# Five of six layer norms keep their centred rows in PSUM

**Profiler page.** One profiled execution on the slowest core, in us unless ns is written; L12 is line 12 of the kernel. 1 busy time (PEld: TensorE's weight loads), 2 busy tenths in 40 slices (PEclk: granted clock), 3 DMA queues, 4 the chain that ended last, 5 costly groups with the idle time before them and its releaser, 6 DMA issues.

```text
span 117.6 us, 4141 instructions; the slowest of 8 cores (116.1 to 117.6 us)
## 1 busy us (share of the span) xinstructions
PE 111.1 (95%) x1693; PEld 75.8 (64%) x1693; DVE 88.8 (76%) x212; ACT 81.5 (69%) x132; POOL 50.0 (43%) x70
## 2 busy tenths in 40 slices
PE   6999999899997999989999999999999999998991
PEld 4786589575564557533578746766577776776780
DVE  3257734899899999999999899999988416045682
ACT  4148357894473789993986898787679899965450
POOL 8910098999089699899950000000007000001011
PEclk9999999999999999999999999999999999999999
DMA  3999940089101920008355200000000000000001
GB/s 90 151 267 324 290 174 3 14 329 268 42 6 35 277 85 6 0 28 262 108 165 167 71 0 6 0 6 6 0 0 8 6 0 6 8 0 0 6 0 45
DMA packets 3813, 9.57 MB, mean 81 GB/s; under 512 B 593, under 2 KB 1489, under 8 KB 3794
## 3 DMA queue, kind: packets, MB, share of 16 engines
q1 hardware_dynamic: 3794, 9.30, 26.6%
HBM read 4.56 MB, written 0.13 MB: 40 GB/s over the span
## 4 chain that ended last, share of the span: by engine, by line
issue 49%; PE 27%; POOL 17%; DVE 4%; POOLq 1%; ACT 1%
POOL k_stack L399 5%; POOL k_hl L434 4%; PE psum L611 3%; PE psum L754 3%; PE psum L739 2%; PE psum L719 2%; PE psum L725 2%; DVE mx L976 2%; POOL c_hl L426 2%; PE psum L625 2%; PE psum L642 2%; POOL q_diag L456 2%; PE psum L649 2%; PE psum L669 1%; PE psum L658 1%
## 5 line engine op out<-in xcount | busy, mean ns | idle before, releaser
L976 DVE TENSOR_REDUCE mx<-psum 128x1 f32<-128x500 f32 x84 | 51.7, 671 | 1.7 <-PE psum L754 1.3
L525 ACT ACTIVATE shared<-psum 125x896 f32<-125x896 f32 x48 | 41.4, 920 | 5.7 <-PE psum L783 5.5
L420 POOL TENSOR_TENSOR rstd<-mv,minus_half 128x1 f32<-128x1 f32 x6 | 3.4, 570 | 53.6 <-DVE mv L874 53.6
L754 PE MATMUL psum<-k_hl,q_max 64*128 64x500 f16 (+1 forms) x84 | 23.8, 379 | 1.7 <-DVE mx L976 0.7
L800 PE MATMUL psum<-shared,v_ext 125*32 125x112 f32 x576 | 19.6, 263 | 0.0
L783 PE MATMUL psum<-q_diag,k_stack 64*128 64x112 f16 x384 | 17.6, 211 | 0.1
L800 PEld LDWEIGHTS psum<-shared,v_ext 125*32 125x32 f32 x576 | 13.3, 109 | 4.0 <-issue 2.7
L783 PEld LDWEIGHTS psum<-q_diag,k_stack 64*128 64x128 f16 x384 | 11.8, 94 | 5.9 <-issue 3.7
L434 POOL TENSOR_TENSOR k_hl<-k,k_hl 128x500 f16<-128x500 f32 x12 | 13.9, 1162 | 1.2 <-ACT k L506 1.1
L754 PEld LDWEIGHTS psum<-k_hl,q_max 64*128 64x128 f16 (+1 forms) x84 | 6.5, 93 | 11.0 <-DVE mx L976 5.4
L499 ACT ACTIVATE k_hl<-psum,weights_b 128x500 f16<-128x500 f32 x12 | 8.1, 679 | 6.5 <-PE psum L725 4.2
(11 more groups left out here) (157 smaller groups left out, 170.2 us busy)
## 6 DMA issues: line engine op xcount, KB each, us to landing
k_stack<-k_hl SPq DMA_DIRECT2D x24, 187.5 KB, 3.0
c_in<-ctx SPq DMA_DIRECT2D x2, 750.0 KB, 7.1
c_in<-ctx SPq DMA_DIRECT2D x3, 250.0 KB, 6.2
c_hl<-ctx SPq DMA_DIRECT2D x1, 750.0 KB, 11.0
weights_d<-pack_d SPq DMA_DIRECT2D x1, 576.5 KB, 11.7
weights_a<-pack_a SPq DMA_DIRECT2D x1, 328.0 KB, 3.3
weights_c<-pack_c SPq DMA_DIRECT2D x1, 270.0 KB, 7.0
weights_b<-pack_b SPq DMA_DIRECT2D x1, 192.5 KB, 5.0
```

The lines of the kernel that those rows point to most:

```text
L525: nc.scalar.activation(probs[0:KP, n % PBUF, :].rearrange("p (h c) -> p h c", h=2), psum[0:KP, pair:pair + 2, 0:HQ // 2], ACT.Exp, scale=SCALE
L754: nc.tensor.matmul(bank[:, 0:CH], q_max[b][part, first:first + P], k_hl[b][part, 0, c * CH:(c + 1) * CH], start=True, stop=True).then_inc( ...
L976: dve.tensor_reduce(mx[:, b, r * KC + c:r * KC + c + 1], ring_bank(step)[:, 0:CH], AX.X, ALU.max).then_inc(mx_done, 1)
```

**Old kernel.**

| of the kernel before | |
|---|---|
| time, median of 3 runs | 119.17 us (119.08 to 119.31) |
| time of the profiled execution | 119.38 us |
| its span on the slowest core | 117.6 us (cores: 116.1 to 117.6) |
| granted TensorE clock | 1.000 on all cores |
| PE busy | 111.1 us (95%) |
| VectorE (DVE) busy | 88.8 us (76%), 212 instructions |
| ScalarE (ACT) busy | 81.5 us (69%) |
| GpSimd (POOL) busy | 50.0 us (43%) |
| row maxima, DVE line 976 | 84 instructions, 51.7 us, 671 ns each; 1.7 us idle before them |
| DVE busy in 34.0 to 42.0 us | 7.97 of 8.00 us |
| DVE busy in 60.0 to 70.0 us | 9.01 of 10.00 us |
| DVE busy in 80.0 to 90.7 us | 10.18 of 10.70 us |
| DVE busy in 90.7 to 104.0 us | 4.07 of 13.30 us |

**Task.**

```python
def _layernorm(x, axis=-1, eps=1e-05):
    m = jnp.mean(x, axis=axis, keepdims=True)
    v = jnp.var(x, axis=axis, keepdims=True)
    return (x - m) / jnp.sqrt(v + eps)
# x: (32, 56, 128), ctx: (32, 1500, 128), 16 heads of 8, feed-forward width 512
x = _layernorm(x + linear_attention(x))            # feature maps of 32, elu + 1
x = _layernorm(x + cross_attention(x, ctx, ctx))   # softmax over 1500 keys
x = _layernorm(x + ffn(x))                         # W1, a sine term, relu, W2
```

**Patch.** The centred rows are written back over their source, and `apply` reads them from there. `to_norm(n)` is the PSUM bank of norm n for n in (0, 1, 3, 4, 5), and `before_ln[:, n, :]` in SBUF for n = 2, so norm 2 computes as before.

```diff
 def statistics(n):
     ...
                     dve.wait_ge(ln_var[n], 1)
-                    dve.tensor_scalar(before_ln[:, n, :], to_norm(n), mv[:, n, 0:1], None, ALU.subtract).then_inc(ln_centred[n], 1)
+                    dve.tensor_scalar(to_norm(n), to_norm(n), mv[:, n, 0:1], None, ALU.subtract).then_inc(ln_centred[n], 1)
 ...
                     if kind == "apply":
                         k = at[0]
                         dve.wait_ge(ln_rstd[k], 1)
                         dve.wait_ge(ln_centred[k], 1)
-                        dve.tensor_scalar(after_ln[:, k, :], before_ln[:, k, :], rstd[:, k:k + 1], None, ALU.mult).then_inc(ln_done[k], 1)
+                        dve.tensor_scalar(after_ln[:, k, :], to_norm(k), rstd[:, k:k + 1], None, ALU.mult).then_inc(ln_done[k], 1)
```

**After the run.** Faster: a run takes 0.71% less time than it did.

The changed kernel takes 118.53 us, the median of five runs (118.07 to 118.59), against 119.28 us for the kernel before on the same chip (five runs, 119.08 to 119.31). The ratio is 0.9929, 95% interval 0.9914 to 0.9945: 0.75 us less by the medians, 0.85 us by the ratio (0.0071 x 119.28). The profiled execution took 118.07 us.

What follows compares the result with a forecast made beforehand. The prediction took VectorE as the limit from 34 to 42 us (busy 7.97 of 8.00 us). It summed -0.84 + 0.23 = -0.6 us, took 0.5 us, and forecast 118.7 us, range 118.2 to 119.3 us.

Steps and rivals of the forecast that it cites:

- The mechanism: At `apply.1`, 34 to 42 us: a GpSimd operation on SBUF stalls it; a PSUM source saves 1.19 - 0.35 = 0.84 us.
- One premise: GpSimd does not hold VectorE instructions reading PSUM: the centring takes 350 ns each of five times, also beside GpSimd work.
- The dearer applies: `apply.0`, `apply.3`, `apply.4` and `apply.5` each take 0.064 us more from PSUM, together 0.2 to 0.25 us.
- The loss on the way: 60 to 90 us: other engines limit too, the last entry's maxima may move less; gain taken as 0.5, not 0.6 us.
- Writing the centred rows to PSUM: At the centring: its PSUM output costs nothing, since `apply` waits 0.28 us longer for GpSimd's power anyway.
- The way to slower: Saving absorbed between 60 and 90 us, or stall passed to VectorE's next SBUF-to-SBUF operation: 119.4 us; slower by over 0.2%: 0.12.

**Why the prediction was right.**

The prediction was 118.7 us in a range of 118.2 to 119.3; 118.53 us was measured, against 119.28 for the kernel before. The mechanism was the one that it named. Two of its terms were too large, a cost of 0.23 us that was 0.14 and a loss of 0.1 us that did not come, and both erred the same way, so the gain was 0.75 us where 0.5 had been forecast.

**The main cause** is a wait of VectorE for GpSimd. In the kernel before, the apply of norm 1, a tensor_scalar of VectorE from SBUF to SBUF, begins at 34.41 us, 0.02 us after a GpSimd subtraction in SBUF, and takes 1.19 us where the same instruction elsewhere takes 0.286. With its source in PSUM it takes 0.34 us beside the same subtraction, and the next row maximum starts 1.11 - 0.26 = 0.85 us earlier. With norm 1 alone changed the kernel took 118.45 us against 119.35 (ratio 0.9913, 0.9884 to 0.9943); with norm 1 alone put back and all others left changed it took 119.32 us (ratio 0.9984, 0.9957 to 1.001). So the gain is that of one instruction in six.

**That it is the GpSimd instruction under way, and nothing about the norms**, two kernels show that keep everything in SBUF. With that one subtraction split into two halves of 0.66 us the apply took 0.72 us and the kernel 118.80 us (ratio 0.9946). With the apply moved one row maximum later, so that it met only the rest of the subtraction, it took 0.61 us and the kernel 118.65 us (ratio 0.9934). In these two kernels and in the kernel before, the apply ended 0.08 to 0.09 us after the GpSimd instruction that it met, on all eight cores. The Trainium skill, "SBUF — State Buffer", section "Who interferes with whom", says that VectorE and GpSimd share a pair of SBUF ports as an exclusive lock: whoever is first has it for the whole instruction, and copy, cast and tensor_scalar need it in their 2-port modes. The 1.19, 0.72 and 0.61 us agree. The Trainium skill, "VectorE: DVE Perf Modes", section "Why PSUM operands drop a tier", says that a PSUM operand rules those modes out; 0.34 us beside GpSimd work agrees with that too. The traces show who waits and until when; the port itself no trace shows.

**One premise was right, but not on the rows it was read from.** The prediction took it for a sign that the centring, which reads PSUM, never took more than 350 ns beside GpSimd work. On core 0, whose rows it read, four of the five centrings began 0.04 to 0.05 us ahead of the GpSimd instruction (32.39 against 32.43 us, 107.36 against 107.40), so they were first and could not have been held, and the fifth met only the last 0.11 us of one. Another core of the same execution does bear it out: on core 6 the first centring begins at 15.87 us inside a GpSimd subtraction (15.29 to 16.42 us) and takes 0.35 us.

**The dearer applies: right in kind, too large in size.** The prediction charged 0.064 us (0.350 - 0.286) for each of the four other changed applies, 0.23 us together. The instructions did become that much longer (350 ns against 286 at the median), and about 0.14 us of it reached the end:

- The apply of norm 0 cost 0.06 us. From its start to the first row maximum the kernel before took 4.66 to 4.68 us on seven of the eight cores, the kernel after 4.73 to 4.74 us on five. On these cores a VectorE product with both inputs in SBUF (line 971) begins inside a GpSimd subtraction and ends 0.41 to 0.42 us after it, and the subtraction comes 0.06 us later, as it waits for casts that VectorE makes behind the apply. (On the other cores VectorE's product began first and took 0.56 us, and the way is 3.9 to 4.3 us.)
- The apply of norm 3 cost 0.02 us (1.82 us to the next VectorE work before, 1.84 after).
- The two applies at the end cost 0.06 us together (0.31 us to the first store, then 0.37). They stand back to back, but the second waits for GpSimd's power and starts 0.03 us after it in both kernels, so the longer first one is hidden.

**The loss on the way did not come.** The prediction took off 0.1 us from its sum because VectorE is idle for 1 us between 60 and 70 us, which it read as other engines setting the pace there. The 0.85 us arrive whole: from the row maximum behind the apply to the last copy of the attention output pass 67.83 us before and 67.83 us after the change, each the median of the eight cores. And the reading of the idle time was wrong. It consists of 23 gaps of about 0.03 us between one VectorE instruction and the next (0.79 us together) and a single wait for another engine, here for the kernel before (who waited for whom: us in total, times, longest):

```profile
DVE mx L976 <- PE psum L754: 0.2, 1, 0.2
```

The sum with the terms as measured is -0.85 + 0.06 + 0.02 + 0.06 = -0.71 us. The medians say -0.75, and in the profiled executions the stretch from VectorE's first instruction of the first norm to the end of the span fell by 0.73 us (101.12 to 100.39, medians of the eight cores). With norm 1 alone put back the same stretch is 0.14 us longer than in the kernel before, which is the price of the four other applies by itself.

**Writing the centred rows to PSUM cost nothing**, as predicted: the centring takes 359 ns instead of 350, and the apply still waits 0.27 us longer for GpSimd's power (0.28 before).

**The way to slower** supposed that the wait would pass to the next SBUF-to-SBUF operation of VectorE. It did not: behind the apply come seven row maxima, which read PSUM, and the cast that is held later on (last section) takes 0.99 us in both kernels.

**What to carry to other kernels.**

When one execution of a VectorE instruction is several times longer than its median, and both source and destination are in SBUF, look at what GpSimd runs at that moment: if the long one ends just after the GpSimd instruction, it was held. Where the stretch is bound by VectorE, the whole wait is in the kernel's time, and there are three cures, in the order of what they took from the wait here: a PSUM source (0.85 us, the kernel 0.90 faster), a place in the order later in that GpSimd instruction (0.58, the kernel 0.70), a shorter GpSimd instruction (0.47, the kernel 0.55). The PSUM source is dearer by 64 ns wherever nothing was held, so change the held instance alone, and charge the others only where their end is waited for: by another engine, or by what stands behind them on the same engine, as with the apply of the first norm here.

An engine's idle share does not say that another engine limits it: look at how long the single gaps are, and what ends them (here 0.79 of 0.99 us were gaps of 0.03 us between instructions).

**What the runs showed of the hardware that was not expected.**

A held tensor_scalar ends only 0.08 to 0.09 us after the GpSimd instruction, although it takes 0.286 us alone. A held cast of 500 columns ends 0.27 to 0.28 us after it and takes 0.41 alone, and the product with two SBUF inputs ahead of the row maxima (line 971, 384 columns) ends 0.41 to 0.42 us after it and takes 0.56 where it goes first. So 0.14 to 0.20 us of each pass while it waits.

The wait goes both ways. With VectorE first, by 0.05 us, GpSimd's power takes 0.66 us beside an SBUF-to-SBUF subtraction, instead of 0.55 beside one that reads PSUM; from the trace of the kernel after, core 0, GpSimd and VectorE at norm 2:

```profile
87.16 0.66 POOL L420 TENSOR_TENSOR rstd<-mv,minus_half 128x1 f32<-128x1 f32 x1 [28.07 <-DVE mv L874]
...
87.11 0.29 DVE L876 TENSOR_SCALAR before_ln<-before_ln,mv 128x128 f32<-128x128 f32 x1
```

On core 1 of the same execution the product of line 971 goes first, by 0.05 us, and the GpSimd subtraction takes 1.50 us instead of 1.13.

Other waits of the same look are still there after the change. One is that product, on the way to the first row maximum (1.25 us on core 0, against 0.56 where it goes first). The other is a cast of VectorE from SBUF to SBUF, which takes 0.99 us where 0.41 is usual, and began inside a GpSimd product that ends 0.27 us before it does (core 0, VectorE and GpSimd):

```profile
46.60 0.99 DVE L1019 CAST c_hl<-c_in 128x500 f16<-128x500 f32 x1
...
46.38 0.94 POOL L456 TENSOR_TENSOR q_diag<-q_st,weights_c 128x448 f16<-128x448 f16 x1
```

What they cost the kernel was not tried.
